# Softplus by ScalarE's own function, two more folds on GpSimd, longer rings and a new order in a macaron block

### What is the reference?

```python
x = x + 0.5 * ffn(layernorm(x), w1, w2, w3)        # LN0
x = x + ssm(layernorm(x), W_x, W_dt, b_dt, A_log, D_param)   # LN1
x = x + 0.5 * ffn(layernorm(x), w1, w2, w3)        # LN2

def ffn(x, w1, w2, w3):       # weights quantised to -1, 0, 1; hidden 1408
    return (sigmoid(x @ q(w1).T) * (x @ q(w2).T)) @ q(w3).T

def ssm(x):                   # 16 states per channel, rank 128
    dt_raw, b, c = split(x @ W_x.T)
    dt = softplus(dt_raw @ W_dt.T + b_dt)
    h[t] = exp(dt[t] * a) * h[t - 1] + dt[t] * b[t] * x[t]
    return (h * c).sum(over the 16 states) + x * D_param
```

### What was edited?

- Softplus is one ACT function that reads the projection's bank; Abs, Relu, Exp, Ln, the two Identity steps and three POOL operations per chunk go. u = dt * x stays on POOL, at place 140.
- The decays of a new chunk wait for the reads of z alone.
- POOL folds the squares of LN1 (seven chunks) and x for LN0 (six chunks), and TensorE's matmuls for that variance and mean go from four k-tiles to one.
- The ring `dbx` has 4 places (3), `prod` 7 (4); dt and u move out of the shared tile.
- All four order tables are new.

```diff
-DBX_RING, PROD_RING, X_RING, Y_RING = 3, 4, 3, 2
+DBX_RING, PROD_RING, X_RING, Y_RING = 4, 7, 3, 2
...
 AT_ACT = dict(
-    bc_read=101, ... logs=[112, 112, 120, 120], square1=80, std1=90, ... z_read=[110, 110, 112, 112],
+    bc_read=102, ... square1=72, std1=90, ... z_read=[112, 112, 112, 112],
 AT_POOL = dict(
-    ... softplus=[131, 131, 131, 132], softplus_first=[132, 132, 140, 140], ...
+    ... fold_sq1=90, fold_x0=120, fold_x0_first=102, u=140, u_first=140, ...
...
 PE:
-                        ln_var_of(1, c + 1)
+                        ln_var_of(1, c + 1, True)
-                        pe.wait_ge(x_loaded[c % 2], 16 * (c // 2 + 2))
-                        ln_mean_of(0, c + 3, x_in[:, c % 2, :, :])
+                        ln_mean_of(0, c + 3, None, stat, c + 3)
 ACT:
             def read_z(c, m, par, bank=stat):
                 act.wait_ge(z_done, 2 * c + m // 2 + 1)
-                nc.scalar.activation(sp_e[:, m, :], bank[:, m % 2, :], ACT.Abs, bias=bdt[:, m:m + 1])
-                nc.scalar.activation(dt[:, par, m, :], bank[:, m % 2, :], ACT.Relu,
+                nc.scalar.activation(dt[:, par, m, :], bank[:, m % 2, :], ACT.Softplus,
                                      bias=bdt[:, m:m + 1]).then_inc(z_read, 1)
-            def softplus_log(c, h):
-                if h == 0:
-                    act.wait_ge(z_read, KD * (c + 1))
-                    nc.scalar.activation(sp_e[:, :, :], sp_e[:, :, :], ACT.Exp, scale=-1.0).then_inc(sp_exp, 1)
...
             def decays(c, n, par, pair):
                 g = NS * c + n
-                if g == 0:
-                    act.wait_ge(first_dt, pair + 1)
-                elif n == 0 and pair == 0:
-                    act.wait_ge(sp_tail, 3 * c)
+                if n == 0:
+                    act.wait_ge(z_read, KD * c + 2 * pair + 2)
...
+            nc.scalar.activation(idle_softplus[:, :], ones[:, 0:1], ACT.Softplus)
...
 DVE:
-            def first_dt_and_u(pair, n):
+            def first_u_of(pair):
                 two = slice(2 * pair, 2 * pair + 2)
-                dve.wait_ge(first_ln, pair + 1)
...
                 dve.wait_ge(z_read, 2 * pair + 2)
-                nc.vector.tensor_tensor(dt[:, 0, two, :], dt[:, 0, two, :], sp_t[:, two, :], ALU.add).then_inc(first_dt, 1)
-                dve.wait_ge(first_dt, pair + 1)
                 nc.vector.tensor_tensor(u[:, 0, two, :], dt[:, 0, two, :], xln[:, two, :], ALU.mult).then_inc(first_u, 1)
 POOL:
+            def dt_times_xln(c, par):
+                pool.wait_ge(z_read, KD * (c + 1))
+                nc.gpsimd.tensor_tensor(u[:, par, :, :], dt[:, par, :, :], xln[:, :, :], ALU.mult).then_inc(u_done, 1)
...
-                    for h in due(at(AT_POOL, c, "softplus"), now):
-                        softplus_step(pool, nc.gpsimd, c + 1, 1 - par, h)
+                    if now == at(AT_POOL, c, "fold_sq1"):
+                        fold_squares(1, c + 1)
+                    if now == at(AT_POOL, c, "u"):
+                        dt_times_xln(c + 1, 1 - par)
...
+                    if now == at(AT_POOL, c, "fold_x0"):
+                        pool.wait_ge(ln_var[0], c + 2)
+                        pool.wait_ge(x_loaded[c % 2], 16 * (c // 2 + 2))
+                        fold(pool, nc.gpsimd, fold_x[0], c + 3, square[0], x_in[:, c % 2, :, :])
```

More of the change, by code:

```diff
@@ L45 @@
 AT_PE = dict(
[L46 to L51, removed]
@@ L52 @@
-    up2_last=[153, 153, 153, 153, 153, 153, 153, 153, 153, 153, 153], var0=153, var0_first=153, var1=143,
-    var1_first=153, var2=140, var2_last=153, xz=151, xz_first=153, z0=151, z0_first=153, z1=151, z1_first=153)
-AT_ACT = dict(
[L55 to L64, removed]
@@ L65 @@
-AT_DVE = dict(
[L66 to L71, removed]
@@ L72 @@
-AT_POOL = dict(
[L73 to L77, removed]
+    down1=[122, 122, 132, 142], down1_first=[132, 150, 151, 152], down2=[153, 153, 153, 153],
@@ new lines @@
+    down2_last=[153, 153, 153, 153], mean0=152, mean0_first=153, mean1=143, mean1_first=153, mean2=112,
+    mean2_last=130, spread0=153, spread0_first=153, spread1=151, spread1_first=153, spread2=140,
+    spread2_last=153, up1=[3, 40, 40, 41, 41, 41, 73, 80, 80, 80, 111],
+    up1_first=[13, 30, 30, 50, 60, 61, 63, 63, 63, 63, 82],
+    up2=[143, 143, 143, 150, 151, 151, 152, 152, 152, 152, 153],
+    up2_last=[153, 153, 153, 153, 153, 153, 153, 153, 153, 153, 153], var0=153, var0_first=153, var1=150,
@@ new lines @@
+    var1_first=153, var2=123, var2_last=133, xz=151, xz_first=153, z0=151, z0_first=153, z1=152, z1_first=153)
+AT_ACT = dict(
+    bc_read=102, bc_read_first=110, d_xln=152, d_xln_first=152, dt_raw=102, dt_raw_first=110,
+    gate1=[0, 1, 11, 12, 12, 20, 22, 32, 40, 40, 41], gate1_first=[0, 2, 2, 12, 12, 12, 30, 30, 30, 40, 42],
+    gate2=[80, 92, 102, 102, 112, 112, 122, 132, 140, 141, 150],
+    gate2_last=[62, 62, 71, 72, 90, 91, 110, 111, 120, 120, 121], hi1=[2, 2, 20, 21, 21, 40, 41, 41, 41, 41, 41],
+    hi1_first=[2, 11, 12, 20, 20, 40, 40, 41, 42, 50, 50],
+    hi2=[100, 110, 122, 131, 131, 140, 140, 141, 142, 150, 150],
+    hi2_last=[70, 80, 90, 92, 100, 111, 111, 120, 122, 130, 130], square0=122, square0_first=130, square1=72,
+    square1_first=81, square2=50, square2_last=30, std0=141, std0_first=140, std1=90, std1_first=91, std2=60,
+    std2_last=40, x_hi0=151, x_hi0_first=150, x_hi2=70, x_hi2_last=50, z_read=[112, 112, 112, 112],
+    z_read_first=[112, 112, 112, 112])
@@ new lines @@
+AT_DVE = dict(
+    centre0=123, centre0_first=123, centre1=73, centre1_first=81, centre2=50, centre2_last=23,
+    hid1=[2, 10, 20, 21, 22, 30, 32, 33, 42, 43, 43], hid1_first=[2, 10, 12, 13, 22, 30, 32, 33, 42, 50, 50],
+    hid2=[90, 110, 112, 113, 130, 130, 132, 141, 142, 142, 142],
+    hid2_last=[71, 72, 80, 82, 93, 103, 112, 113, 122, 130, 130], norm0=143, norm0_first=143, norm1=93,
+    norm1_first=101, norm2=70, norm2_last=43, recip0=142, recip0_first=142, recip1=92, recip1_first=100,
+    recip2=62, recip2_last=42, res1=[62, 71], res1_first=[61, 72], res2=[153, 153], res2_last=[143, 152])
@@ new lines @@
+AT_POOL = dict(
+    add_y=30, add_y_last=2, fold_sq0=140, fold_sq0_first=140, fold_sq1=90, fold_sq1_first=90, fold_sq2=50,
+    fold_sq2_last=40, fold_x0=120, fold_x0_first=102, lo1=[41, 41, 42, 42, 42, 42, 42, 42, 42, 42, 42],
+    lo1_first=[11, 21, 21, 40, 40, 41, 41, 41, 41, 41, 41],
+    lo2=[111, 131, 141, 142, 142, 142, 142, 142, 142, 142, 142],
+    lo2_last=[90, 92, 92, 111, 111, 121, 122, 131, 141, 141, 141], u=140, u_first=140, x_lo0=152,
+    x_lo0_first=152, x_lo2=71, x_lo2_last=61)
@@ L123, in macaron @@
         prod = carve(PROD_RING)
-        dt = carve(2)
-        u = carve(2)
         sums = carve(X_RING + Y_RING)
@@ L139, in macaron @@
         gam = sb("gam", [P, 3])
-        minus_one = sb("minus_one", [P, 1])
+        idle_softplus = sb("idle_softplus", [P, 1])
         idle_tanh = sb("idle_tanh", [P, 1])
@@ L144, in macaron @@
         x_in = sb("x_in", [P, 2, KD, TC])
-        sp_l = sb("sp_l", [P, KD, TC])
+        dt = sb("dt", [P, 2, KD, TC])
+        u = sb("u", [P, 2, KD, TC])
         xln = sb("xln", [P, KD, TC])
@@ L163, in macaron @@
         bc_dram = nc.dram_tensor("bc_dram", (2, BC, TC), F32, kind="Internal").ap()
-        sp_e = sb("sp_e", [P, KD, TC])
-        sp_t = sb("sp_t", [P, KD, TC])
         decay = [pb(f"decay{i}", [P, 2, TC]) for i in range(2)]
@@ L190, in macaron @@
         half_hi, half_lo = sem("half_hi"), sem("half_lo")
-        first_abs = sem("first_abs")
-        first_exp, first_ln, first_w_done = sem("first_exp"), sem("first_ln"), sem("first_w_done")
-        first_tail, first_dt, first_u = sem("first_tail"), sem("first_dt"), sem("first_u")
+        first_u = sem("first_u")
         first_dbx = sem("first_dbx")
@@ L223, in macaron @@
         z_done, z_read = sem("z_done"), sem("z_read")
-        sp_plus1 = sem("sp_plus1")
-        sp_exp, sp_w, sp_ln, sp_tail = sem("sp_exp"), sem("sp_w"), sem("sp_ln"), sem("sp_tail")
         u_done, d_xln_done = sem("u_done"), sem("d_xln_done")
@@ L300, in bcast @@
             return row.unsqueeze(1).to_broadcast([P, KD, TC])
-        def softplus_step(waits, engine, c, par, h):
-            if h == 0:
[L305 to L316, removed]
         def token_half(j):
@@ L832, in _ @@
             hidden_hi(0, 0, KH - 1)
+            act.wait_ge(params_loaded, 16 * 6)
+            nc.scalar.activation(a_neg[:, :, :], a_neg[:, :, :], ACT.Exp).then_inc(a_exp, 1)
+            act.wait_ge(a_exp, 1)
+            nc.scalar.activation(a_neg[:, :, :], a_neg[:, :, :], ACT.Copy, scale=-1.0).then_inc(a_ready, 1)
             ln_square_of(0, 2)
@@ L848, in _ @@
             for pair in range(2):
-                two = slice(2 * pair, 2 * pair + 2)
                 act.wait_ge(z_done, pair + 1)
                 for m in range(2 * pair, 2 * pair + 2):
[L852 to L856, removed]
-                act.wait_ge(first_exp, pair + 1)
```

(37 more changed lines are left out.)

### What did one profiled run look like?

The page is one execution under the profiler, slowest core; times in us unless marked ns, Lnnn a source line. Parts: engine busy times, 40 slices in busy tenths (PEclk is TensorE's granted clock), DMA queues, the critical chain, the costliest instruction groups (busy, mean ns, idle before and its releaser), DMA issues.

```text
span 835.1 us, 14030 instructions
## 1 busy us (share of the span) xinstructions
PE 656.1 (79%) x4946; PEld 538.0 (64%) x4946; DVE 678.4 (81%) x1089; ACT 555.2 (66%) x1165; POOL 662.1 (79%) x517
## 2 busy tenths in 40 slices
PE   4698595278879898888889889889889887147688
PEld 4486484166768676776678667767678766136567
DVE  4952799789978997898969996998789896899721
ACT  5662755866796768765895678676976597366141
POOL 0351498999899989989899989998999989699211
PEclk9898798779999999999999998999999999669889
DMA  9400269767865978396848795697839682897400
GB/s 362 134 1 8 95 153 204 175 136 158 187 153 125 204 170 185 65 214 134 188 104 185 152 192 138 137 192 167 189 83 216 146 183 71 186 197 147 89 1 26
DMA packets 42726, 122.12 MB, mean 146 GB/s; under 512 B 5920, under 2 KB 14880, under 8 KB 42656
## 3 DMA queue, kind: packets, MB, share of 16 engines
q0 software_dynamic: 19152, 69.74, 43.8%
q1 hardware_dynamic: 23504, 51.49, 20.5%
HBM read 47.03 MB, written 4.46 MB: 62 GB/s over the span
## 4 chain that ended last, share of the span: by engine, by line
POOL 32%; PE 22%; DVE 17%; ACT 12%; issue 12%; DMA 4%; DVEq 0%; POOLq 0%; ACTq 0%
PE work L428 15%; POOL shared L1215 13%; DVE states L988 10%; POOL hid_lo L1199 7%; POOL shared L1228 6%; PE stat L428 6%; DMA shared<-shared 4%; DVE shared L999 3%; ACT decay L787 2%; PE decay L428 1%; POOL shared L316 1%; DVE q L1033 1%; ACT q L805 1%; ACT tanh L725 1%; POOL sp_t L310 1%
## 5 line engine op out<-in xcount | busy, mean ns | idle before, releaser
L428 PE MATMUL work<-x_hi,q 128*128 128x256 f16 x1408 | 327.0, 281 | 41.0 <-DVE hid L954 22.7
L1215 POOL TENSOR_TENSOR shared<-shared,b_row 128x1024 f32<-128x1024 f32 x127 | 351.0, 2780 | 5.4 <-DVE states L988 4.6
L428 PE MATMUL work<-x_lo,q 128*128 128x256 f16 x1408 | 326.2, 281 | 0.0
L988 DVE TENSOR_TENSOR_SCAN states<-decay,last_state,shared 128x256 f32<-128x256 f32 x448 | 302.4, 737 | 8.4 <-ACT decay L787 2.4
L787 ACT ACTIVATE decay<-shared,a_neg 128x256 f32<-128x256 f32 x512 | 220.7, 468 | 85.4 <-DVE states L988 81.3
L1199 POOL TENSOR_TENSOR hid_lo<-hid,hid_hi 128x256 f16<-128x256 f32 x176 | 147.0, 1245 | 58.3 <-ACT hid_hi L733 58.1
L428 PEld LDWEIGHTS work<-x_hi,q 128*128 128x128 f16 x1408 | 142.7, 101 | 69.4 <-DVE hid L954 29.6
L428 PE MATMUL work<-hid_hi,q 128*128 128x256 f16 x693 | 165.2, 284 | 25.2 <-POOL hid_lo L1199 21.3
L1228 POOL DMA_DIRECT2D shared<-shared x126 | 152.9, 1218 | 20.2 <-DMA shared<-shared 19.3
L428 PE MATMUL work<-hid_lo,q 128*128 128x256 f16 x693 | 164.9, 284 | 0.0
L999 DVE TENSOR_TENSOR shared<-states,c_row 128x1024 f32<-128x1024 f32 x128 | 155.7, 1217 | 7.9 <-DVE states L988 0.5
(11 more groups left out here) (116 smaller groups left out, 709.1 us busy)
## 6 DMA issues: line engine op xcount, KB each, us to landing
shared<-shared POOLq DMA_DIRECT2D x133, 512.0 KB, 6.7
b_row<-bc_dram SPq DMA_DIRECT2D x32, 512.0 KB, 4.7
c_row<-bc_dram SPq DMA_DIRECT2D x32, 512.0 KB, 6.1
x_in<-xT SPq DMA_DIRECT2D x8, 512.0 KB, 7.6
outT<-shared SPq DMA_DIRECT2D x7, 512.0 KB, 3.4
shared<-w1T SPq DMA_DIRECT2D x4, 704.0 KB, 7.5
shared<-w2T SPq DMA_DIRECT2D x4, 704.0 KB, 11.7
shared<-w3T SPq DMA_DIRECT2D x3, 768.0 KB, 13.4
```

Of the source, the lines that this page charges most:

```text
L428: return nc.tensor.matmul(out, lhsT, rhs, start=start, stop=stop)
L988: nc.vector.tensor_tensor_scan(out=states[:, k, :], data0=decay[pair][:, k % 2, :], data1=dbx[:, g % DBX_RING, k, :], initial=state, op0=A ...
L1215: nc.gpsimd.tensor_tensor(dbx[:, g % DBX_RING, :, :], u[:, par, :, :], bcast(b_row[:, group % 2, n % ROWS, :]), ALU.mult).then_inc(dbx_don ...
```

### How long did it take before?

| what | before |
|---|---|
| median of 3 runs | 837.57 us (837.25 to 841.78) |
| the profiled execution's own time | 836.91 us |
| its span in the profile | 835.1 us |
| POOL busy | 662.1 us (79%) |
| DVE busy | 678.4 us (81%) |
| PE (TensorE matmul) busy | 656.1 us (79%) |
| ACT (ScalarE) busy | 555.2 us (66%) |
| mean granted TensorE clock | 0.92 of full speed |

### What was predicted before the run?

The prediction took POOL's instruction stream to set the loop's period, with VectorE close behind. Its sum was 837.6 - 12 (loop) - 7 (before the first scan) = 818.6, say 818 us, range 804 to 832.

### Did it help?

New time over old: 0.9628, so faster.

The changed kernel took 807.71 us (median of 4 runs, 806.72 to 809.69) against 838.8 us before (4 runs, 837.25 to 841.78): a ratio of 0.9628, 95% interval 0.9593 to 0.9663, or 31 us less.

A forecast was written before the change was run, and what follows sets the result against it.

The forecast's parts named there:

- The start: Before the first scan: Softplus shortens the chain from z, first scan near 88.5 us instead of 95.9, about -7 us.
- The size for the loop: Seven chunks: POOL loses 7.2 us each, gains 2.7 per fold; net -16 us, of which 12 credited.
- The folds counted as a net cost: LN1's squares (seven chunks) and LN0's x (six): 2.7 us more POOL work each; TensorE's 3 us less only shortens waits.
- The rings counted at nothing: In the loop: longer rings take slack out of POOL's and VectorE's order; no time of their own in the sum.
- the new order counted as neutral: In the loop: the new order of instructions was counted as neutral, with no time in the sum.
- The slower end: In-order VectorE and TensorE wait for folds and late u, 1 to 2 us per chunk beyond the saving: about 845; slower 0.06.
- Chunk 7: The chunk after the seven that the loop's terms cover; the prediction gave it no term.

### Why was the prediction right in its sum and wrong in several of its terms?

The forecast was 818 us (804 to 832), faster; measured were 807.7. Direction and range held, and the gain came out as 31 us instead of about 20. The main cause has two parts. ScalarE's own Softplus took some 50 us of work off POOL and 8 us out of the chain ahead of the first scan; alone, with the old rings, the old order and no new folds, it brought the kernel from 838.8 to 824.7 us. The longer rings, the new order and the folds together brought it from there to 807.7, a further 17 us; taken out of the changed kernel one at a time, the rings are worth 14.1 us and the folds 8.4.

**The start was right.** Forecast: the first scan at 88.5 us instead of 95.9, and 7 us gained. Measured: 88.09 us, the first product 7.8 us earlier, and no stage behind it grew by more than 0.4 us. The Trainium skill, "ScalarE activation tables: per-element evaluation and per-set limits", under "What a function is on this engine", says that with the same operands an activation takes the same time whichever table it reads, and that functions of different sets are one load of 1283 ns apart. The trace agrees: Softplus took 470 ns in the mean, Relu on the same operands 475 before, and all seven loads for Softplus in the loop 1283 ns, as many as Ln had needed.

**The size for the loop came out near, partly by luck; its mechanism held only in part.** Forecast: POOL's stream sets the period; it loses 7.2 us per chunk and gets back 2.7 for each fold, 16 us net, of which 12 reach the time. Measured: chunks 0 to 6, in which these terms lie, became 16.4 us shorter, 6.3 of them in one chunk whose clock also differed, and POOL's busy time fell by 24.2 us (662.1 to 637.9). But the busy time of an engine did not simply become time. With Softplus alone POOL had 7 us less per chunk, and chunks 0 to 6 became 7.5 us shorter in all; at the forecast's rate of 12 us of time for 16 of POOL's work, the 51 us that it took off POOL (seven times 7.2) would have given 38. Without the folds POOL had 23.0 us less to do over the whole kernel than with them, and the kernel took 8.4 us more; the forecast booked the thirteen folds at 35 us of POOL's work, 26 us of time at the same rate. Too much credit for the work taken away and the wrong sign for the folds cancelled in the sum.

Before the change POOL was busy 84 of 89 us of a chunk and waited for the rest. Once work was gone, waits between the in-order engines took its place: with Softplus alone VectorE waited 20.7 us for the decays in chunks 1 to 6 (2.4 before) and POOL 19.6 us for places in the ring (3.4 before). With three whole-tile operations put back on POOL in each chunk of the changed kernel, 53.2 us of work, it took 852.7 us, 45 more; but they stood in one block just ahead of a fold that TensorE and VectorE wait for, so this price holds for that place and does not show that POOL's total was the limit.

**The folds counted as a net cost: wrong.** The forecast booked them as 2.7 us each on POOL against some 3 us per chunk of TensorE's time that "only shortens waits". Taken out of the changed kernel, they cost 8.4 us (816.1). TensorE's matmuls for LN1's variance and LN0's mean stand in the streams that VectorE waits for: without the folds TensorE was busy 8.7 us more in chunks 1 to 6, VectorE waited 8.6 us instead of 3.8 for LN0's mean, and these chunks took 4.5 us more.

**The rings counted at nothing: wrong; the new order counted as neutral: open.** With the old rings in the new order the kernel took 821.8 us, 14.1 us more: POOL waited 35.2 us for a place in the ring of three, against nothing to speak of with four. In the old order the same rings were worth 2.7 us, though in a kernel that stalled elsewhere. The order's own share was not isolated, because the two kernels that differ only in it (847.0 and 816.1 us) also differ in the stall of TensorE at the reads of z, the projection that Softplus takes in. With the old rings kept, the new order and the folds together brought 2.9 us (824.7 to 821.8). What is shown is that rings, folds and order together gave the 17 us, that the first two are worth 14 and 8 us when taken out one at a time, and that these sum to more than the 17, so they work together. The longer rings on the kernel before, or in the old order without the stall, were not tried, so whether they needed Softplus or the new order is open. The traces do show what goes with the order: VectorE's wait for the standard deviation of the layer norms in chunks 1 to 6, 17.0 us before and 13.9 with Softplus alone, is 4.5 us in the changed kernel, without the folds and with the old rings alike.

**The slower end** was feared from places in the order where in-order streams wait. The forecast priced it at 1 to 2 us in each chunk. The changed kernel did not have it, but the mechanism is real and larger than priced: with Softplus in the old order and the reads of z two places late, TensorE stood still for 6 us in each chunk, and the kernel took 849.7 us instead of 824.7.

**Chunk 7** was left out of the sum. It became 3.3 us shorter with the whole change and 1.5 us longer with Softplus alone. VectorE's work in it stayed at 67.0 us, and its waits there, 3.8 us before, are gone in the changed kernel. Why Softplus alone made it longer was not followed up.

### What carries over to other kernels?

Where three in-order engines are all some 90% full, the busiest one is not a price list: taking 7 us of its work away per period gave under 1 us per period at the old order, and giving 7 back to the new order, in one block at a sensitive place, cost 6.4. Count a cut in work as room first, and ask what can fill it: longer rings, work moved from another engine, a new order. Here these brought 17 us behind a cut that brought 14; whether they would have brought as much without it was not tried. When a part of a change is tried alone, or a load is put back, look first for a wait that its own placement makes: a bank that is read behind work paced by another engine cost 25 us here, and of the 45 us of the load put back 23 show as VectorE's longer wait for the standard deviation, behind one late fold.

### What did the runs show of the hardware?

ScalarE needed nothing beyond the load itself for a switch of tables here: the last Softplus read ended at 85.80 us, the load ran from 85.81 for 1.28 us and the first decay began at 87.10. The Trainium skill, "ScalarE: Activation LUTs", under "What ACT_TABLE_LOAD costs", adds a drain of about 1380 ns to the 1283 ns of the load; the load's time agrees, and the drain does not show in this trace, so the measured 1.3 us is what a switch costs here.

TensorE's clock costs time even where TensorE is not full. In the changed kernel chunk 3 (343.68 to 429.46 us) ran at a granted clock of 1.00 throughout (2.4 GHz) and took 85.8 us; chunks 2 and 4 with the same work had stretches at the lower level (1.2 GHz), a mean of 0.96, and took 88.1 and 87.9. TensorE was busy 3.0 us less in chunk 3 and the chunk 2.2 to 2.4 us shorter. The difference stands in VectorE's waits: 3.9 us for the tanh and 0.9 for LN0's mean in chunk 2, against 2.4 and none in chunk 3. The longest of them, first in chunk 2, behind a stretch at 1.2 GHz, then at the same place in chunk 3:

```profile
330.75 0.42 DVE L907 SCALAR_TENSOR_TENSOR hid<-tanh,work 128x256 f32<-128x256 f32 x1 [2.74 <-ACT tanh L702]
```

```profile
416.47 0.42 DVE L907 SCALAR_TENSOR_TENSOR hid<-tanh,work 128x256 f32<-128x256 f32 x1 [1.25 <-ACT tanh L702]
```

In the 4 us ahead of the first fall in chunk 2 TensorE was busy 2.2 us, and 2.2 us at the same place in chunk 3, so these rows do not say why it fell in one and not in the other. Of the 13.6 us of the loop, 6.3 lie in chunk 3: before, it had the lowest clock of the six, 0.94, and took 92.0 us. Some of the loop's gain in these two executions is therefore the clock's.
